# A sandwich-norm transformer kernel: x kept without its mean, transposed unscaled, and the inverse standard deviation applied to products

## The diff under test

x is kept without its mean. At the start ScalarE subtracts the mean of the input from x (`move`), and for the last update adds it back (`move`, part 1), in place of the `fix` that followed each update. The layer's output is centred in its PSUM bank by VectorE (a new pass in `bstat`), and `back` is then one instruction, with no shift. From the second layer on TensorE transposes x itself, neither centred further nor scaled (`lntr` waits for x, not for its normalised copy); the normalising pass of ScalarE is left for the first layer only. rstd of x is applied where products come out: as a scale in the activations of the route and of silu, and as a scalar in `powers`, `hmul` and the biased products of the last layer. The experts' layer is left unscaled, and its epsilon is multiplied by the variance of x instead. ORDER is another list; it stems from a version in which the weights were split in halves, while here each pair is split whole, as before. Left out below are most of the lines of ORDER.

```diff
--- before
+++ after
 ORDER = """
-stats.0 norm.0 xhi.0 w.0 bias.0 warm.0 warm.1 stats.1 w.1 warm.2 w.2 norm.1 warm.3 warm.4 bias.0.1 xlo.0 ropek.0
-warm.5 lntr.0 warm.6 rope.0 xlo.1 xhi.1 evac.0 w.3 w.4 qhi.0 qlo.0 warm.7 kkeep.0 ropek.1 max.0 warm.8 warm.9
...
+warm.0 stats.0 norm.0 w.0 stats.1 warm.1 warm.2 xlo.0 warm.3 warm.4 warm.5 warm.6
+warm.7 xhi.0 bias.0 warm.8 warm.9 warm.10 warm.11 w.1 lntr.0 w.2 kv.0 norm.1
+ropek.0 warm.12 warm.13 warm.14 rope.0 w.3 evac.0 kv.0.1 xlo.1 xhi.1 kv.0.2 bias.0.1
+warm.15 w.4 qlo.0 ropek.1 max.0 max.1 w.5 kv.0.3 kkeep.0 warm.16 rope.1 qhi.0
+warm.17 warm.18 q.0 max.2 orders.0 plo.0 max.3 lntr.1 qlo.1 w.6 max.4 evac.1
...
-d.0.6 w.30 g.1.8 u.1.9 hhi.1.4 htr.1.1 d.1.3 htr.0.2 hhi.0.5 d.0.7 hlo.0.5 w.31 silu.1.2 u.1.10 g.1.9 hlo.1.4
-g.1.10 hhi.1.5 bstat.0.2 u.1.11 d.0.8 hmul.1.2 d.0.9 g.1.11 d.1.4 back.0.2 d.1.5 d.1.6 htr.1.2 w.32 hlo.1.5
-norm.0.3 fix.1.2 d.1.7 d.1.8 bstat.1.2 d.1.9 xlo.0.3 lntr.0.3 g.0.12 u.0.12 u.0.13 u.0.14 xhi.0.3 back.1.2
-norm.1.3 g.0.13 g.0.14 xlo.1.3 xhi.1.3 lntr.1.3 w.33 silu.0.3 g.0.15 u.0.15 hmul.0.3 w.34 u.1.12 hhi.0.6 hlo.0.6
...
+u.0.11 d.0.6 d.0.7 htr.0.2 hhi.1.4 g.1.10 htr.1.1 d.1.3 d.0.8 bstat.0.2 w.31 d.0.9
+back.0.2 u.1.8 d.1.4 u.1.9 g.1.11 u.1.10 d.1.5 u.1.11 lntr.0.3 silu.1.2 d.1.6 htr.1.2
+d.1.7 g.0.12 g.0.13 w.32 d.1.8 d.1.9 hmul.1.2 xhi.0.3 hhi.1.5 xlo.0.3 u.0.12 g.0.14
+g.0.15 u.0.13 lntr.1.3 w.33 hlo.1.5 move.0.1 u.0.14 bstat.1.2 back.1.2 xlo.1.3 xhi.1.3 silu.0.3
...
@@ -161,7 +170,7 @@
         rsf = tiles(top, "front_rstd", [P, 1], F32)
         mvb = tiles(top, "back_mean_var", [P, 3], F32)
         rsb = tiles(top, "back_rstd", [P, 1], F32)
-        shift = tiles(top, "back_minus_shift", [P, 1], F32)
+        xmean = tiles(top, "x_mean_minus_plus", [P, 2], F32)
         offs = tiles(top, "front_minus_mean_rstd", [P, 1], F32)
         mhalf = sb(top, "minus_half", [P, 1], F32)
         cfac = sb(top, "order_factor", [P, 8], F32)
@@ -247,7 +256,8 @@
                               "qkept", "vp_ready", "chi", "clo", "route_diff", "route_exp", "hs", "hhi", "hlo",
                               "powers", "silu", "g_biased", "hmul", "x_final"))
         fvar_done, frstd_done, bvar_done, brstd_done = (sems(n) for n in ("fvar", "frstd", "bvar", "brstd"))
-        offs_ready, x_fixed = sems("front_offset"), sems("x_fixed")
+        x_new = sems("x_new")
+        offs_ready, x_moved, centred = sems("front_offset"), sems("x_mean_moved"), sems("output_centred")
         max_done, exp_done, phi_done, plo_done, ctx_done = (sem(n) for n in ("max", "exp", "phi", "plo", "ctx_normed"))
 
         PASSES = ((0, 0), (0, 1), (1, 0))
@@ -494,7 +504,9 @@
 
             def route(t):
                 act.wait_ge(diff_ready[t], 1)
-                act.activation(small[t][:, 1:2], small[t][:, 0:1], ACT.Exp).then_inc(exp_ready[t], 1)
+                act.wait_ge(frstd_done[t], 2)
+                act.activation(small[t][:, 1:2], small[t][:, 0:1], ACT.Exp,
+                               scale=rsf[t][:, :]).then_inc(exp_ready[t], 1)
 
             def hhi(t, n):
 
@@ -521,7 +533,8 @@
                 act.wait_ge(g_done[t], c + 1)
                 if c >= 1:
                     act.wait_ge(hmul_done[t], c)
-                act.activation(sg[t][:, 0:w], Gb[t][:, 0:w], ACT.Silu).then_inc(silu_done[t], 1)
+                act.wait_ge(frstd_done[t], 3)
+                act.activation(sg[t][:, 0:w], Gb[t][:, 0:w], ACT.Silu, scale=rsf[t][:, :]).then_inc(silu_done[t], 1)
 
             def orders():
                 act.wait_ge(cfac_diff, 1)
@@ -534,10 +547,14 @@
                 act.activation(xn[t][:, :], X[t][:, :], ACT.Identity, bias=offs[t][:, :],
                                scale=rsf[t][:, :]).then_inc(xn_ready[t], 1)
 
-            def fix(t, n):
-                act.activation(X[t][:, :], X[t][:, :], ACT.Identity, bias=shift[t][:, :]).then_inc(x_fixed[t], 1)
-
-            mine = {"norm": norm, "fix": fix, "w": lambda i, n: w_hi_part(i), "orders": lambda t, n: orders(), "bias": lambda t, n: bias(n),
+            def move(t, n):
+
+                if n:
+                    act.wait_ge(lntr_done[t], 4)
+                    act.wait_ge(fvar_done[t], 4)
+                act.activation(X[t][:, :], X[t][:, :], ACT.Identity, bias=xmean[t][:, n:n + 1]).then_inc(x_moved[t], 1)
+
+            mine = {"norm": norm, "move": move, "w": lambda i, n: w_hi_part(i), "orders": lambda t, n: orders(), "bias": lambda t, n: bias(n),
                     "xhi": xhi, "evac": lambda t, n: evac(t), "qhi": lambda t, n: qhi(t),
                     "kkeep": lambda t, n: kkeep(t), "qkeep": qkeep, "exp": lambda u, n: exps(u),
                     "phi": lambda u, n: phi(u), "chi": lambda t, n: chi(t), "route": lambda t, n: route(t),
@@ -570,7 +587,9 @@
             def norm(t, n):
 
 
-                dve.wait_ge(frstd_done[t], n + 1)
+                dve.wait_ge(frstd_done[t], 1)
+                dve.tensor_scalar(xmean[t][:, 0:1], mvf[t][:, 0:1], -1.0, None, ALU.mult)
+                dve.tensor_scalar(xmean[t][:, 1:2], mvf[t][:, 0:1], 1.0, None, ALU.mult)
                 dve.tensor_scalar(offs[t][:, :], mvf[t][:, 0:1], rsf[t][:, :], -1.0, ALU.mult,
                                   ALU.mult).then_inc(offs_ready[t], 1)
 
@@ -646,21 +665,29 @@
             def bstat(t, n):
 
                 dve.wait_ge(*((dense_done[t], 1), (moed_done[t], 1), (d_done[t], 3), (d_done[t], 4))[n])
-                mean_var(Ob[t][:, :], t, mvb, bvar_done)
+                if n == 1:
+
+                    ch.link(dve.bn_stats(st6[t][:, :], Ob[t][:, :]))
+                    ch.link(dve.bn_aggr(mvb[t][:, 0:2], st6[t][:, :]))
+                    dve.tensor_scalar(mvb[t][:, 2:3], mvf[t][:, 2:3], EPS, mvb[t][:, 1:2], ALU.mult,
+                                      ALU.add).then_inc(bvar_done[t], 1)
+                else:
+                    mean_var(Ob[t][:, :], t, mvb, bvar_done)
+                dve.tensor_scalar(Ob[t][:, :], Ob[t][:, :], mvb[t][:, 0:1], None, ALU.subtract).then_inc(centred[t], 1)
 
             def back(t, n):
 
                 dve.wait_ge(brstd_done[t], n + 1)
-                if n:
-                    dve.wait_ge(x_fixed[t], n)
-                dve.tensor_scalar(shift[t][:, :], mvb[t][:, 0:1], rsb[t][:, :], -1.0, ALU.mult, ALU.mult)
-                ch.link(dve.scalar_tensor_tensor(out=X[t][:, :], in0=Ob[t][:, :], scalar=rsb[t][:, :], in1=X[t][:, :],
-                                                 op0=ALU.mult, op1=ALU.add))
+                dve.wait_ge(centred[t], n + 1)
+                dve.wait_ge(x_moved[t], 2 if n == 3 else 1)
+                ins = dve.scalar_tensor_tensor(out=X[t][:, :], in0=Ob[t][:, :], scalar=rsb[t][:, :], in1=X[t][:, :],
+                                               op0=ALU.mult, op1=ALU.add)
                 if n < 3:
+                    ins.then_inc(x_new[t], 1)
+                    dve.wait_ge(x_new[t], n + 1)
                     mean_var(X[t][:, :], t, mvf, fvar_done)
                 else:
-                    dve.tensor_scalar(X[t][:, :], X[t][:, :], shift[t][:, :], None,
-                                      ALU.add).then_inc(x_ready[t], 1)
+                    ins.then_inc(x_ready[t], 1)
 
             def route(t):
 
@@ -705,8 +732,10 @@
                 dve.wait_ge(tayin_done[t], 1)
                 dve.wait_ge(s_lp, 16)
                 dve.wait_ge(cfac_done, 1)
-                dve.tensor_copy(pw[t][:, 0, :], Tb[t][:, 0:P])
-                ch.link(dve.tensor_tensor(d, Tb[t][:, P:2 * P], lp[:, :], ALU.subtract))
+                dve.wait_ge(frstd_done[t], 3)
+                dve.tensor_scalar(pw[t][:, 0, :], Tb[t][:, 0:P], rsf[t][:, :], None, ALU.mult)
+                ch.link(dve.scalar_tensor_tensor(out=d, in0=Tb[t][:, P:2 * P], scalar=rsf[t][:, :], in1=lp[:, :],
+                                                 op0=ALU.mult, op1=ALU.subtract))
                 for m in range(1, NORD + 1):
                     if m == 2:
                         ch.link(dve.tensor_scalar(dabs[t][:, :], d, -1.0, None, ALU.mult))
@@ -722,19 +751,27 @@
                 if c == 3:
                     dve.wait_ge(g_done[t], 4)
                     dve.wait_ge(s_late, 16)
-                    dve.tensor_tensor(z[t][:, :], Gb[t][:, :], late_rows[:, 0:H], ALU.add).then_inc(gbias[t], 1)
+                    dve.wait_ge(frstd_done[t], 4)
+                    dve.scalar_tensor_tensor(out=z[t][:, :], in0=Gb[t][:, :], scalar=rsf[t][:, :],
+                                             in1=late_rows[:, 0:H], op0=ALU.mult, op1=ALU.add).then_inc(gbias[t], 1)
 
             def hmul(t, c):
                 w = 2 * P if c == 2 else H
                 dve.wait_ge(u_done[t], c + 1)
-                up = Ub[t][:, 0:w]
+                dve.wait_ge(frstd_done[t], 4 if c == 3 else 3)
+                up = Ub[t][:, :]
                 if c == 3:
-                    up = xn[t][:, :]
-                    ch.link(dve.tensor_tensor(up, Ub[t][:, :], late_rows[:, H:2 * H], ALU.add))
```

(70 more changed lines are left out.)

## What the kernel has to compute

```python
def _layernorm(x, axis=-1, eps=1e-05):
    m = jnp.mean(x, axis=axis, keepdims=True)
    v = jnp.var(x, axis=axis, keepdims=True)
    return (x - m) / jnp.sqrt(v + eps)

x = x + _layernorm(attention(_layernorm(x)))   # 32 heads of 16, 8 KV heads, rope, causal, biases
x = x + _layernorm(experts(_layernorm(x)))     # x @ base.T + the top 2 of 28 rank-8 adapters
x = x + _layernorm(taylor(_layernorm(x)))      # 6 powers of (gate - point), times up; plus
                                               # silu(x @ gw.T) * (x @ uw.T) @ dw.T of width 1248
x = x + _layernorm(glu(_layernorm(x)))         # silu(x @ w1.T + b1) * (x @ w2.T + b2) @ w3.T + b3
```

## Where the time went without the edit

| what | value |
|---|---|
| time, median of 3 | 184.98 us (184.72 to 185.05) |
| profiled execution: time, span of its slowest core | 185.9 us, 184.1 us |
| TensorE (PE) busy | 153.8 us, 84% |
| VectorE (DVE) busy | 109.4 us, 59% |
| ScalarE (ACT) busy | 107.2 us, 58% |
| GpSimd (POOL) busy | 100.5 us, 55% |

### Its profile

The page is one execution under the profiler, slowest core; times in us unless marked ns, Lnnn a source line. Parts: engine busy times, 40 slices in busy tenths (PEclk is TensorE's granted clock), DMA queues, the critical chain, the costliest instruction groups (busy, mean ns, idle before and its releaser), DMA issues. The chain is left out here.

```text
span 184.1 us, 2738 instructions; the slowest of 8 cores (182.6 to 184.1 us)
## 1 busy us (share of the span) xinstructions
PE 153.8 (84%) x972; PEld 122.4 (66%) x972; DVE 109.4 (59%) x253; ACT 107.2 (58%) x193; POOL 100.5 (55%) x76
## 2 busy tenths in 40 slices
PE   6539999688977977477999989999999997898970
PEld 3338777586855855465767758887788985675750
DVE  2162966999889999997362482622014037736483
ACT  2556599999899959962241873036724454354220
POOL 8859993000097681783093696051998684519011
PEclk9996999999999999999999999999999999999998
DMA  5995335100033354087015064103377460000002
GB/s 123 282 319 146 107 133 171 42 4 4 0 111 120 116 171 117 0 280 277 18 16 214 3 225 156 72 4 114 114 225 215 133 214 14 0 0 4 0 2 112
DMA packets 6209, 20.13 MB, mean 109 GB/s; under 512 B 690, under 2 KB 1074, under 8 KB 6196
## 3 DMA queue, kind: packets, MB, share of 16 engines
q1 hardware_dynamic: 6196, 19.96, 33.7%
HBM read 19.43 MB, written 0.52 MB: 108 GB/s over the span
## 5 line engine op out<-in xcount | busy, mean ns | idle before, releaser
L381 POOL TENSOR_TENSOR weights_hi_lo<-weights_raw,weights_hi_lo 128x1024 fp32r<-128x1024 f32 (+1 forms) x33 | 78.0, 2375 | 49.8 <-ACT weights_hi_lo L433 49.5
L300 PE MATMUL bank<-weights_hi_lo,xT_hi_lo 128*128 128x512 f32 (+1 forms) x336 | 73.9, 364 | 7.3 <-DVE weights_hi_lo L557 3.2
L300 PEld LDWEIGHTS bank<-weights_hi_lo,xT_hi_lo 128*128 128x128 f32 x336 | 55.7, 191 | 18.9 <-issue 4.4
L433 ACT ACTIVATE weights_hi_lo<-weights_raw 128x1024 fp32r<-128x1024 f32 (+1 forms) x35 | 36.4, 1049 | 5.1 <-PE bank L762 3.4
L481 ACT ACTIVATE probs<-bank,minus_max 128x128 f32<-128x128 f32 (+1 forms) x64 | 23.2, 463 | 0.1
L513 ACT ACTIVATE hT_hi_lo<-bank 128x512 fp32r<-128x512 f32 (+2 forms) x12 | 6.5, 546 | 26.3 <-PE bank L308 13.9
L883 PE MATMUL bank<-weights_hi_lo,hT_hi_lo 128*128 128x512 f32 x72 | 19.4, 403 | 0.7 <-ACT hT_hi_lo L513 0.7
L876 PE MATMUL bank<-weights_hi_lo,hT_hi_lo 128*128 128x512 f32 (+1 forms) x66 | 18.0, 406 | 1.0 <-ACT hT_hi_lo L513 1.0
L618 DVE TENSOR_REDUCE minus_max<-bank 128x2 f32<-128x512 f32 (+1 forms) x24 | 16.3, 684 | 1.8 <-PE bank L813 1.7
L698 DVE TENSOR_TENSOR hT_hi_lo<-bank,hT_hi_lo 128x512 fp32r<-128x512 f32 (+3 forms) x14 | 8.2, 592 | 14.8 <-ACT hT_hi_lo L513 13.8
L623 DVE TENSOR_TENSOR probs_lo<-bank,probs_hi 128x512 f16<-128x512 f32 x24 | 16.1, 683 | 0.9 <-ACT probs_hi L489 0.8
(11 more groups left out here) (106 smaller groups left out, 202.7 us busy)
## 6 DMA issues: line engine op xcount, KB each, us to landing
weights_raw<-w SPq DMA_DIRECT2D x34, 512.0 KB, 3.9
x<-x SPq DMA_DIRECT2D x2, 256.0 KB, 5.0
late_rows<-rows SPq DMA_DIRECT2D x1, 512.0 KB, 6.0
out<-x SPq DMA_DIRECT2D x2, 256.0 KB, 2.0
weights_raw<-w SPq DMA_DIRECT2D x1, 256.0 KB, 2.8
constants_f<-cf SPq DMA_DIRECT2D x1, 147.0 KB, 2.9
constants_bf<-cb SPq DMA_DIRECT2D x1, 64.0 KB, 9.1
local_point<-rows SPq DMA_DIRECT2D x1, 64.0 KB, 5.2
```

Of the source, the lines that this page charges most:

```text
L300: ins = pe.matmul(bank, xT[t][:, a, k * P:(k + 1) * P], weight(name, k, b, per_pair), start=n == 0 and x == 0, stop=final and n == 3 and x ...
L381: pool.tensor_tensor(ring[:, i % RING, 1, 0:n], raw[:, i % RAW, 0:n], ring[:, i % RING, 0, 0:n].bitcast(F32), ALU.subtract).then_inc(w_lo, 1)
L433: act.activation(ring[:, i % RING, 0, 0:n], raw[:, i % RAW, 0:n], ACT.Copy).then_inc(w_hi, 1)
```

## Forecast, written ahead of the run

VectorE and ScalarE were taken to bound the attention, with TensorE waiting around the last layer boundary; 2 + 1.5 + 1.5 + 0.8 + 0.6 - 1.4 = 5.0 us off 184.98 gave likeliest 180.0 us, range 176.5 to 184.2.

## Timing with the edit

New time over old: 1.0203, so slower.

| kernel | median us | slowest core's span in its profile | ratio to before, with its 95% interval |
|---|---|---|---|
| before | 184.98 | 184.1 | 1 |
| after | 189.05 (187.38 to 189.35) | 187.6 | 1.0203 (1.0143 to 1.0264) |

The account below looks back on a forecast made before the run.

Parts of the forecast that it names:

- the sum: Whole kernel: 2 + 1.5 + 1.5 + 0.8 + 0.6 - 1.4 = 5.0 us off 184.98.
- its way to the other side: Order for finer splits makes engines wait 2.4 us for whole ones at three places: 187 us; chance of slower 0.13.
- The opening: First tile's split of x goes ahead of the second weight pair, bringing rope and attention 2 us forward.
- The first tile's boundaries in the attention: Transposes there no longer wait for statistics, so TensorE's idle time comes back: 1.5 us less, an estimate.
- centring passes: New VectorE passes of about 0.7 us; two or three lie in the full attention stretch: 1.4 us more.
- The last layers: Gains forecast from the last layer boundary to the end: boundary 1.5, product with silu 0.8, tail 0.6 us.
- last boundary: Between 150 and 160 us, 1.5 of TensorE's 1.73 us idle come back as transposes need no statistics.
- last layer's product: Product with silu, 1.90 us before, now reads its first input from PSUM: 0.8 us less, an estimate.
- tail: The end loses the final addition of 0.49 us and the shift ahead of it: 0.6 us less.

## Afterwards

### Why the prediction was wrong

The prediction took 5 us off 184.98, and the kernel took 189.05 us, ratio 1.0203 (1.0143 to 1.0264).

**The main cause: the list puts whole GpSimd weight splits ahead of, or beside, work that the first tile needs.** A weight split is the subtraction of 2.4 us with which GpSimd makes the low part of a weight pair. With three of them moved behind that work (and one exponential of ScalarE moved ahead of the last pair's high part) the kernel took 183.59 us, ratio 0.9935 to the kernel before (0.9895 to 0.9975), 5.4 us less than with the change as it was. Some of that is luck: of the 4.9 us by which the median core ended earlier, 0.8 lie in the opening, which this run did not touch.

One split stood ahead of the inverse standard deviation (rstd) at the first tile's second boundary, so that VectorE waited 1 us for it in a stretch where it is nearly always busy; with this split alone moved the way from the first tile's first update to its second took 19.8 us, for 20.7, where the clock stayed up, and the ratio was 1.0046 (1.0002 to 1.0089). The others ran beside VectorE's small copies of the experts' route. The gate copy took 1.56 us, and 0.29 with the splits moved; it had been held before the change too, at 1.52, so this part won back more than the list had cost. A copy of two numbers a row took 1.87 us, for 0.17 before, beside a split that no run moved: this loss is in every run of the new list. TensorE waited with them, 2.6 us for the experts' output, and on three of the eight cores its clock fell at 65 to 75 us, to as little as 0.66.

The step that failed here is the sum: it has no term for such waits, and no row was read for leaving them out, as the two GpSimd lists were not laid beside the rstd that they hold. The prediction named them only as its way to the other side, an order for finer splits that makes engines wait for whole ones, with 187 us and a chance of 0.13. Whether the list is better with weights split in halves, no run shows. The list is not the only cause: under the list before, the new arithmetic was slower too, at 187.41 us, ratio 1.0108 (1.0059 to 1.0156). There six cores fell to a lower clock at 75 to 85 us, where the kernel before keeps 1.00, and the two cores that kept it ended at 180.6 us, for 180.5 before.

**The clock had no term in the sum.** Work done sooner no longer fills TensorE's waiting later. In the new list TensorE stood idle twice for 1.06 us at the end of the second tile's attention, and the dense product behind ran 14 matmuls in 6.12 us at a granted clock of 0.50, that is 1.2 of 2.4 GHz. With eight matmuls on zeros put into the two idle times the clock stayed at 1.0 on all cores, the stretch took 20.0 us on every core in place of 21.2 to 22.5, and the kernel 187.18 us. The idle times alone do not settle it: with the three splits moved they are as long as that on all eight cores, and on four of these the clock stayed at 1.0 there. The prediction counted TensorE's idle time as time to be won back and gave its clock no place.

**The opening, 2 us forward: this step failed.** The first tile's first update of x came at 54.6 us in the median, for 52.8 before. On a core without a stall K's rope does start at 15.07 us, for 18.18 before, but Q's rope, which waits for Q's product, came only 1.0 us sooner (19.10 for 20.10) and the first update 0.5 us (53.4 for 53.9). Two things stood against it. On two cores the split of the second weight pair, 1.23 to 1.87 us before, took about 5 us beside GpSimd's bias subtraction and its next split, and on two more 2.5; with the bias subtraction put early again it took 1.23 to 1.57 us on all cores and the kernel 187.01 us. And TensorE's clock fell at 10 to 20 us on six cores. With the bias subtraction early, the way from the split of x to the first update took 41.7 us on the one core that kept the clock, and 42.1 to 43.4 on the seven that did not; on that core the update came at 52.1 us, where the cores before lie at 52.3 to 53.9. So on the one core with neither fault the opening is 0.7 us ahead of the median before, and not 2. Why the clock falls there stays open; none of the runs changed the matmuls there.

**The first tile's boundaries in the attention, 1.5 us less 1.4 for the centring passes: the size came out larger, and at another place.** With all three faults of the list mended (three splits moved, zeros in the two idle times, the bias subtraction early) the stretch between the first tile's first and second update takes 18.6 us, against 18.2 before: the shorter chain shows no gain there, where VectorE is nearly always busy and the copy of two numbers still takes 1.87 us, for 0.17 before. What the centring passes cost there is not separated from that. The next two stretches gain 0.9 and 1.1 us (20.0 for 20.9, 14.1 for 15.2). Together that is 1.6 us, where the prediction had counted 0.1.

**The last layers, 2.9 us (last boundary 1.5, last layer's product 0.8, tail 0.6): this step held.** From the second tile's second update to the end the kernel takes 70.8 us on every core, for 73.4 before: 2.6 less. TensorE is busy all of 150 to 160 us, the product with silu takes 0.69 us for 1.90, and from the last statistics to the end it is 2.62 us instead of 3.15. How the 2.6 us divide between the boundary and the product is not shown. The list has a part in it: under the list before, the same arithmetic gains 1.1 us there, and 0.4 us are lost on three cores whose clock fell.

With the three places mended at once the kernel is at 0.985 of the one before (0.9817 to 0.9883), 2.8 us less on 184.98. By the medians of the cores its last VectorE instruction ends at 176.7 us, for 180.5 before, so 3.8 us earlier: 0.5 lost in the opening, 1.6 and 2.6 gained behind it. The time gains a microsecond less than the median core, since the spans of its cores lie 2.7 us apart (177.9 to 180.6), for 1.5 before, and the slowest sets the time. So of the 5.0 us forecast the opening is missing (0.5 lost for 2 gained), and a microsecond by that spread; the 1.5 us more at the boundaries make up for part of it.

### What to carry to other kernels

An order of steps may belong to the sizes of the steps it was made for: before taking it over, look up which long instruction of a shared engine stands in the list just ahead of a short one that others wait for. When work moves forward, ask what now fills the place that it left, and look at the granted clock behind the idle time. In a program on several cores read the spans of all of them, since a stall that depends on which of two engines begins first hits some cores only, and the slowest sets the time.

### What the runs showed of the hardware that had not been expected

A VectorE instruction with its operands in SBUF can be held for as long as a GpSimd instruction runs: in the changed kernel a copy of 128x2 numbers took 1.87 us for 0.17, and ended where GpSimd's split ended; beside two GpSimd instructions that followed one another, the split on VectorE took 5.11 us for 1.23, to 17.37 us, 1.08 after the second of them had ended at 16.29. The second had begun at 13.91, after the split's 12.26, and still ran first. The gate copy of 128x28 into PSUM, in the same 7 us of splits, kept its 0.31 us, while the one into SBUF took 1.56. Which of the two engines is held goes by which began first: on the four cores where VectorE's split of the second weight pair began ahead of GpSimd's bias subtraction it took 1.22 us and the subtraction 2.8, and on the other four the subtraction took 1.83 us and the split 2.5 to 5.1. The Trainium skill, page "SBUF — State Buffer", section "Who interferes with whom", has VectorE and GpSimd share a pair of ports as an exclusive lock, where the later one "fully blocks"; the trace agrees with it.

TensorE's granted clock halved behind idle times as short as 1.06 us each with only small matmuls between them, on all eight cores of the changed kernel, and matmuls on zeros put into them were enough to keep it at 1.0. With three weight splits moved, the same idle times left it at 1.0 on four cores and not on the other four. The Trainium skill, page "TensorE: Matmul & The Clock Gate", section "What's actually happening", has the clock set by how busy the engine has been; the rows here agree, at 0.50 without the zeros and 1.00 with them.
